# Counting the tokens ahead of each token with two products, and moving three steps before the first tile

## The diff under test

The count in front of a token was one product with a triangular matrix and sixteen with a matrix of ones, one for each tile. Now one product of one column gives the count of each pair of tile and expert, on the partition of that pair; VectorE spreads it over 128 columns (CNTW), and one product with a constant matrix adds the counts of the earlier tiles to the triangular product. VectorE makes the places before the fifth block's taps, not behind them. The first tile's head stands ahead of the decay products (`pair`), and the loads of the first expert rows, with their wait for the scatters, stand behind the second tile's `sort_rows`. Two constant matrices are loaded more.

```diff
-N_CONST = C_REACH + 5
+C_BEFORE = C_REACH + 5
+N_CONST = C_BEFORE + 2
...
+            *((k % EXPERTS == t % EXPERTS) & (k // EXPERTS < t // EXPERTS + n * TILES) for n in range(2))]
...
-CHUNKS = {"rank": (1, 0),
+CHUNKS = {"rank": (2, 0),
...
-    steps = first[:5] + [("sort", 0, 0), ("rank", 0, 0)] + first[5:9] + [("pair", 0, 0)] + first[9:] + [
-        ("flush", 0, ORDER[-1]), ("head", 0, 0), ("turn", 0, 0)]
+    steps = first[:5] + [("sort", 0, 0), ("rank", 0, 0)] + first[5:9] + [("head", 0, 0), ("pair", 0, 0)] + first[9:] + [
+        ("flush", 0, ORDER[-1]), ("turn", 0, 0)]
...
@@ sp_step
                 if kind == "head":
                     sort_rows(t)
-                if kind == "head" and t == 0:
+                if kind == "head" and t == 1:
                     sp.wait_ge(routed, 1)
                     sp.wait_ge(scattered, 16 * TILES)
                     for k in range(WSLOTS):
                         load_rows(k)
...
@@ act_step, head
+                    if t == 0:
+                        act.wait_ge(sp_chain, SP_OPS)
...
@@ pe_step, rank
-                    bank = bank_a(a)
                     pe.wait_ge(hot_ready, 1)
-                    nc.tensor.matmul(bank[:, 0:TE + EXPERTS], lhsT=CONST[:, C_TRI, :], rhs=HOTX, start=True, stop=False)
-                    for c in range(TILES):
-                        one = HOT[:, c * EXPERTS:(c + 1) * EXPERTS]
-                        to = bank[:, (c + 1) * EXPERTS:TE + EXPERTS].rearrange("p (t e) -> p t e", e=EXPERTS)
-                        ins = nc.tensor.matmul(to, lhsT=CONST[:, C_ONE, :],
-                                               rhs=one.unsqueeze(1).to_broadcast([P, TILES - c, EXPERTS]),
-                                               start=False, stop=(c == TILES - 1))
-                    ins.then_inc(a_written, 1)
+                    nc.tensor.matmul(bank_a(a)[:, 0:1], lhsT=HOT, rhs=CONST[:, C_ONE, 0:1], start=True,
+                                     stop=True).then_inc(a_written, 1)
+                    to = bank_a(a + 1)[:, 0:TE + EXPERTS]
+                    nc.tensor.matmul(to, lhsT=CONST[:, C_TRI, :], rhs=HOTX, start=True, stop=False)
+                    pe.wait_ge(a_moved, a + 1)
+                    earlier = CONST[:, C_BEFORE:, :].rearrange("p m t -> p (m t)")[:, 0:TE + EXPERTS]
+                    nc.tensor.matmul(to, lhsT=CNTW, rhs=earlier, start=False, stop=True).then_inc(a_written, 1)
...
@@ vector
             tt(by_expert(HOT), over_tiles(IOTAF), over_experts(FIRST_OF), ALU.is_equal).then_inc(hot_ready, 1)
+            rank = AT["rank", 0, 0][0]
+            dve.wait_ge(a_written, rank + 1)
+            nc.vector.tensor_copy(CNTW, bank_of_a(rank)[:, 0:1].to_broadcast([P, P])).then_inc(a_moved, 1)
...
             for i in ORDER[:AHEAD - 1]:
                 conv_silu(0, i)
-            dve_step(*STEPS[AHEAD])
-
-            rank = AT["rank", 0, 0][0]
-            dve.wait_ge(a_written, rank + 1)
-            counted = bank_of_a(rank)
+
+            dve.wait_ge(a_written, rank + 2)
+            counted = bank_of_a(rank + 1)
...
             nc.vector.tensor_copy(POS[:, :], POSF).then_inc(routed, 1)
+            dve_step(*STEPS[AHEAD])
```

More of the change, by code:

```diff
@@ L114, in constant_matrices @@
         reach.append((k >> lev == of >> lev) & (k <= of))
-    mats = [k == t, *within, k >= 0 * t, k < t, *masks, *np.split(np.concatenate(reach, axis=1), 5, axis=1)]
+    mats = [k == t, *within, k >= 0 * t, k < t, *masks, *np.split(np.concatenate(reach, axis=1), 5, axis=1),
+            *((k % EXPERTS == t % EXPERTS) & (k // EXPERTS < t // EXPERTS + n * TILES) for n in range(2))]
     return np.stack([m.astype(np.float32) for m in mats], axis=1)
@@ L131 @@
 CUT = [0, 2, 5, 8]
-CHUNKS = {"rank": (1, 0), "conv": (0, 1), "flush": (0, 0), "pair": (3, 0), "head": (1, 1), "norm": (0, 0),
+CHUNKS = {"rank": (2, 0), "conv": (0, 1), "flush": (0, 0), "pair": (3, 0), "head": (1, 1), "norm": (0, 0),
           "sort": (0, 0), "mid": (0, PAIRS + 2), "turn": (1, 0), "tail": (1, 0),
@@ L222, in mixer_moe_kernel @@
     STEPS, AT, A_END, D_END = schedule()
-    FIRST = STEPS.index(("pair", 0, 0, *AT["pair", 0, 0]))
+    FIRST = STEPS.index(("head", 0, 0, *AT["head", 0, 0]))
     A_P1 = 3 * GROUPS
@@ L264, in mixer_moe_kernel @@
         ZERO = sb("ZERO", XW)[:, :]
-        ARENA_COLS = 44300
+        ARENA_COLS = 44040
         ARENA = sb("ARENA", ARENA_COLS)
@@ L342, in mixer_moe_kernel @@
         HOT = HOTX[:, 0:TE]
+        CNTW = part(P)
         IOTA, IOTAF = part(EXPERTS), part(EXPERTS)
@@ L1400, in _ @@
             tt(R1, R1, HOT, ALU.mult).then_inc(a_moved, 1)
-            dve.wait_ge(a_moved, rank + 1)
+            dve.wait_ge(a_moved, rank + 2)
             link(nc.vector.reduce_sum(POSF, by_expert(R1), AX.X))
             nc.vector.tensor_copy(POS[:, :], POSF).then_inc(routed, 1)
+            dve_step(*STEPS[AHEAD])
             for n, s in enumerate(STEPS[AHEAD + 1:]):
```

## The program it belongs to

```python
xn = _layernorm(x)
s = mixer(xn)        # in_proj, causal conv of 4 taps + silu, 64 heads of 8, state 128, gated norm, out_proj
g = _silu(ffn(xn))   # below
x = x + s * g

# ffn
route = jax.nn.sigmoid(x @ router_w)            # 8 experts
max_ind = jnp.argmax(route, axis=1)
max_prob = jnp.take_along_axis(route, max_ind[:, None], axis=1)
for e in range(num_experts):
    mask = (max_ind == e)[:, None]
    h = jax.nn.silu(x @ gate_w[e]) * (x @ up_w[e])
    out = out + jnp.where(mask, h @ down_w[e], 0.0)
out = out * max_prob
```

## Baseline

| stretch (us) | length | PE busy | DVE busy | ACT busy | POOL busy | granted clock |
|---|---|---|---|---|---|---|
| 36 to 49 | 13 | 8.52 | 10.46 | 10.28 | 0.00 | 0.87 |
| 49 to 57 | 8 | 7.02 | 7.17 | 6.10 | 3.11 | 1.00 |
| 57 to 66 | 9 | 6.36 | 3.92 | 4.90 | 6.72 | 0.81 |
| 66 to 77 | 11 | 6.51 | 6.60 | 6.22 | 8.81 | 1.00 |
| 77 to 90 | 13 | 9.74 | 9.99 | 1.25 | 11.26 | 0.74 |
| 100 to 110 | 10 | 3.50 | 6.59 | 2.80 | 5.90 | 0.59 |
| 200 to 400 | 200 | 194.15 | 142.31 | 89.69 | 107.43 | 1.00 |
| 400 to 446 | 46 | 27.90 | 31.48 | 12.41 | 29.97 | 0.82 |

### Its profile

The page is one execution under the profiler, slowest core; times in us unless marked ns, Lnnn a source line. Parts: engine busy times, 40 slices in busy tenths (PEclk is TensorE's granted clock), DMA queues, the critical chain, the costliest instruction groups (busy, mean ns, idle before and its releaser), DMA issues. The chain is left out here.

```text
span 446.2 us, 7146 instructions
## 1 busy us (share of the span) xinstructions
PE 380.4 (85%) x2296; PEld 312.1 (70%) x2296; DVE 306.1 (69%) x616; ACT 191.1 (43%) x474; POOL 227.1 (51%) x284
## 2 busy tenths in 40 slices
PE   0885965774999999988999999998999999999453
PEld 0653643634878797957788968877788899999442
DVE  5736956766849385969757467879764667584696
ACT  1335865162272634363363553453455332533511
POOL 3200178875354190744655561907382655937980
PEclk9999889785999999999999999999999999999786
DMA  8960025582344756734664545754675656967934
GB/s 280 309 154 0 13 107 177 165 302 76 109 142 145 240 182 210 252 107 165 200 192 173 183 176 182 224 154 150 219 230 204 193 201 196 317 194 260 255 119 142
DMA packets 56469, 81.40 MB, mean 182 GB/s; under 512 B 5136, under 2 KB 34832, under 8 KB 56304
## 3 DMA queue, kind: packets, MB, share of 16 engines
q1 hardware_dynamic: 54560, 75.82, 53.8%
q0 software_dynamic: 1872, 5.13, 3.1%
HBM read 64.37 MB, written 16.56 MB: 181 GB/s over the span
## 5 line engine op out<-in xcount | busy, mean ns | idle before, releaser
L1064 PEld LDWEIGHTS BANK<-ARENA 128*128 128x128 f32 x736 | 87.7, 197 | 19.3 <-ACT ARENA L900 7.1
L1064 PE MATMUL BANK<-ARENA 128*128 128x128 f32 x736 | 89.0, 281 | 12.5 <-ACT ARENA L900 6.8
L633 POOL TENSOR_TENSOR ARENA<-ARENA 128x512 f32<-128x512 f32 x64 | 83.0, 1308 | 3.8
L1197 DVE SCALAR_TENSOR_TENSOR ARENA<-BANK,CONVC,ARENA 128x511 f32<-128x511 f32 (+2 forms) x72 | 53.7, 748 | 38.5 <-ACT ARENA L749 21.4
L706 POOL DMA_INDIRECT gate_rows<-ARENA x23 | 22.8, 989 | 108.4 <-DVE ARENA L1313 60.4
L966 PE MATMUL BANK<-ARENA,W_MAIN 128*128 128x512 f32 x160 | 74.7, 613 | 0.0
L1018 PE MATMUL BANK<-ARENA 128*128 128x128 f32 x384 | 50.1, 289 | 10.5 <-POOL ARENA L633 9.9
L1018 PEld LDWEIGHTS BANK<-ARENA 128*128 128x128 f32 x384 | 48.7, 203 | 12.8 <-issue 9.1
L966 PEld LDWEIGHTS BANK<-ARENA,W_MAIN 128*128 128x128 f32 x160 | 31.0, 200 | 34.9 <-issue 34.9
L1119 DVE TENSOR_TENSOR ARENA<-ARENA,BANK 128x256 f32<-128x256 f32 (+1 forms) x110 | 49.4, 449 | 6.8 <-POOL ARENA L674 2.9
L1119 DVE TENSOR_TENSOR BANK<-BANK,ARENA 128x512 f32<-128x512 f32 x62 | 42.9, 693 | 3.8 <-ACT ARENA L913 3.8
(11 more groups left out here) (126 smaller groups left out, 621.1 us busy)
## 6 DMA issues: line engine op xcount, KB each, us to landing
ARENA<-source_rows SPq DMA_DIRECT2D x96, 144.0 KB, 3.3
ARENA<-in_w_gate SPq DMA_DIRECT2D x23, 512.0 KB, 3.9
ARENA<-in_w_up SPq DMA_DIRECT2D x23, 512.0 KB, 4.8
ARENA<-in_w_down SPq DMA_DIRECT2D x23, 512.0 KB, 5.8
source_rows<-ARENA SPq DMA_DIRECT2D x16, 288.0 KB, 3.9
ARENA<-in_x SPq DMA_DIRECT2D x8, 512.0 KB, 6.1
ARENA<-x_by_expert SPq DMA_DIRECT2D x23, 129.0 KB, 5.5
ARENA<-gate_rows SPq DMA_DIRECT2D x4, 512.0 KB, 8.7
```

Source lines behind the costliest of these rows:

```text
L633: nc.gpsimd.tensor_tensor(out=rows, in0=E2[par][:, slot, :].unsqueeze(1).to_broadcast([P, HD, HEADS]), in1=rows, op=ALU.mult).then_inc(x_s ...
L1064: ins = nc.tensor.matmul(bank[:, f * P:(f + 1) * P], lhsT=WEXP[:, slot, at:at + P], rhs=FXT[par][:, j, :], start=(j == 0), stop=(j == DK - 1))
L1197: ins = nc.vector.scalar_tensor_tensor(out=acc[:, off:], in0=bank[:, 0:GW - off], scalar=CONVC[:, blk, j:j + 1], in1=acc[:, off:], op0=ALU ...
```

## Timing with the edit

The kernel now needs 0.6% less time.

The changed kernel takes 447.23 us, the median of 20 runs (446.10 to 449.43), and the kernel before 450.14 us (20 runs, 446.64 to 452.82): a ratio of 0.994, 95% interval 0.9921 to 0.9959, so 0.4 to 0.8% faster. Its profiled execution took 447.91 us, its span is 446.1 us.

What follows compares the result with a forecast made beforehand. GpSimd was taken to set the pace before the first tile, and nearly always busy TensorE behind the first expert product. 2.9 us saved less 0.9 added, net 2.0, plus 0.2 made 2.2 us: predicted 447.8 us, range 446.0 to 449.7.

Steps and rivals of the forecast that it cites:

- an earlier start of tile 0: Before the first tile, GpSimd's scatters start right behind POS; earlier POS brings tile 0 forward, 2.2 us in all.
- the forecast sum of 2.2 us: On the chain before tile 0: net 2.0 us from earlier POS, plus 0.2 us from the earlier first head.
- Taking the taps out from in front of POS: On VectorE, the fifth block's taps and a gating move behind POS: 2.9 us less in front of it.
- the way over TensorE and back: Ahead of POS, VectorE waits for the one-column product and spreads its counts: 0.9 us added.
- the wait that decides where they count: In tile 0, VectorE stands 2.91 us until GpSimd's scatters, sources and own tokens are done.
- the two crossings: Part of the 0.9 us added ahead of POS: some 0.3 us, beside 0.28 for the product and 0.29 for a pass.
- the new place of the first head: Ahead of tile 0, sorted rows come sooner, taking a 0.2 us wait on the chain away.
- the decay rates: On VectorE, they come about 0.9 us later but have room until the scatters end.
- The products saved: On TensorE before POS, fifteen fewer products are worth nothing alone, since they ran beside VectorE's other work.
- The way to the other side: Moved taps and slower products push convolutions 4 us; tile 0 ends 1.1 us later, 451.2 us; slower by over 0.2%: 0.09.
- that the shift reaches the end: From tile 0 through the first expert product, TensorE nearly always busy behind it, so the start's shift should reach the end.

## Afterwards

### Why the prediction was right

It forecast 447.8 us and a gain by an earlier start of tile 0; 447.2 us were measured, and the start of tile 0 moved by what was forecast. (450.09 less the forecast sum of 2.2 us is 447.9; the forecast is a tenth below its own sum.)

**The main cause.** Times are counted from the moment HOT is complete. VectorE writes POS, the places of the tokens, 1.9 us earlier (8.0 us from the end of HOT to GpSimd's first scatter, against 9.9), and tile 0's sorted rows are there when the scatters are done. So GpSimd ends tile 0's own tokens earlier, and VectorE's first addition of tile 0 begins 39.0 and 38.9 us behind HOT in two traces, against 41.2 and 41.3 us in two of the three traces of the kernel before and 42.8 in the third, in which TensorE's granted clock stayed at its lower level. The forecast was 2.2 us; measured are 2.2 to 2.4 against those two.

**The terms.** Taking the taps out from in front of POS was put at 2.9 us and the way over TensorE and back at 0.9 us. With the taps alone put back, POS is complete 10.51 us behind HOT in place of 7.69, so the first is 2.8 us. The trace shows 0.91 us for the second: VectorE stands 0.70 us for the one-column product, and the copy behind it takes up 0.21 us before the next instruction. Both terms were right to a tenth, and so was the wait that decides where they count, that for GpSimd in tile 0: 2.92 us, as before. The second was right by luck in its parts: the product took 0.56 us at the lower clock and not 0.28, and what was put down for the two crossings, 0.3 us, was 0.14.

**The step that was sized wrongly: how the gain divides.** The prediction gave the new place of the first head 0.2 us on the chain, the wait for rows that the trace showed, and the whole rest to the places. With the head and the loads behind it put back alone and the places left early, the kernel took 1.0018 of the time before: the scatters ended 1.9 us earlier and GpSimd then stood 2.96 us for tile 0's sorted rows. With the taps put back alone and the head left early, it took 1.0003. In the kernel before, GpSimd waited 0.18 us in one trace, 0.31 in another and not at all in the third for tile 0's rows, so the scatters and the rows reached it within some tenths of a us of each other. So neither half of the change, each with the two products in it, gains anything, and both together gain 2.9 us. The sum came out right because the change moved both. A wait of 0.2 us says how far the second path is behind the first; it does not say what it is worth to move the second one.

A second term hides in this. The prediction let the decay rates come 0.9 us later and called that free, since they had room until the scatters end. With the early head that holds, since the head stands ahead of the decay products then. With the head put back behind them its store was issued 26.6 us behind HOT, against 24.2 in the kernel before, and tile 0 was reached 1.4 us later than there. So part of what putting the head back cost is this delay, and not only the rows' old place.

**The products saved** were called worth nothing alone, because they ran beside VectorE's other work. With the two products alone the kernel took 1.0015 of the time before, so that was right. The reason holds only where the clock rises in time: in one trace of the kernel before, the granted clock stayed at 0.50 while the seventeen products ran, they took 7.4 us in place of 5.6 us, and VectorE stood 1.85 us for them. Nor are they without use to the rest: with the seventeen put back and all else changed, the first scatter came 9.9 us behind HOT again, since VectorE then waits 2.83 us for them where it did the taps before, and the kernel took 1.0040 of the time before (1.0010 to 1.0070), slower than expected and not explained. Four products that kept the clock up ahead of the seventeen, in the kernel before, gained nothing in the median (1.0002, 0.9974 to 1.0030).

**The way to the other side**, that the moved taps and slower products use up the 2.91 us that VectorE waits in tile 0, did not come: the wait stayed at 2.92 us. It was the right place to look for a limit, though. With POS made 2.2 to 2.4 us earlier still, by putting the gatings and the list of experts behind it, 0.71 us of the wait is left.

**The step that held only in part: that the shift reaches the end.** The prediction let the earlier tile 0 reach the first expert product undiminished. That product starts 62.1 and 62.3 us behind HOT in the two traces of the changed kernel, against 63.2 and 63.0 in the two traces before in which the clock rose early: 0.8 to 1.1 us earlier, not 2.2. It ends 1.5 to 2.0 us earlier (68.0 and 67.6 against 69.6 and 69.6), and 3.6 to 4.0 us earlier than in the trace before at the lower clock (71.6). The timelines of the two first traces show what eats a part of it. VectorE (DVE) before, and after, then GpSimd (POOL) after:

```profile
99.25 0.17 DVE L1119 TENSOR_TENSOR ARENA<-ARENA 128x3 f32<-128x3 f32 x1
...
101.67 0.17 DVE L1119 TENSOR_TENSOR ARENA<-ARENA 128x3 f32<-128x3 f32 x1
...
104.70 0.81 DVE L1119 TENSOR_TENSOR ARENA<-ARENA 128x3 f32<-128x3 f32 x1
```

```profile
98.39 0.54 DVE L1121 TENSOR_TENSOR ARENA<-ARENA 128x3 f32<-128x3 f32 x1
...
101.19 1.14 DVE L1121 TENSOR_TENSOR ARENA<-ARENA 128x3 f32<-128x3 f32 x1
...
105.18 0.17 DVE L1121 TENSOR_TENSOR ARENA<-ARENA 128x3 f32<-128x3 f32 x1
```

```profile
97.64 1.27 POOL L636 TENSOR_TENSOR ARENA<-ARENA 128x512 f32<-128x512 f32 x1
...
101.04 2.50 POOL L636 TENSOR_TENSOR ARENA<-ARENA 128x512 f32<-128x512 f32 x2
```

An addition of three columns takes 0.17 us when GpSimd rests, and 0.54 and 1.14 us when it falls into a GpSimd multiplication: the first ends at 98.93, with GpSimd's at 98.91. GpSimd gets tile 2's rows at 97.24 now, and at 102.20 in the first trace before, so there only the third addition meets it. The three together take 1.85 us now and 1.15 before, 0.70 us more. VectorE's taps right ahead of them start 1.79 us earlier than before (51.78 us behind HOT against 53.57), and the first expert product 1.10 us earlier: 0.69 us of the lead is lost between the two. In the other two of these traces the three additions take 1.11 us after and 0.49 before, 0.62 us more, and the lead falls by as much, from 1.38 to 0.76 us. So an engine that comes earlier can get into the way of the next one. The Trainium skill says the same on its page "SBUF — State Buffer", section "Who interferes with whom": a VectorE instruction with two inputs in SBUF contends with a GpSimd instruction that reads SBUF, and the one that comes second blocks until the first is done. These traces agree, with the first addition's end at 98.93 right behind the 98.91 of GpSimd's.

**What stays open.** No run moved the additions away from GpSimd, so what they cost in the end was not measured. The difference of the medians, 2.9 us (1.8 to 3.6 us by the ratio's interval), holds 2.2 us, and yet the first expert products end only 1.5 to 2.0 us earlier in like traces. From there to the end of the span the five traces of the two kernels take 332.2 to 335.1 us, so single traces do not place what is between. How often the kernel before runs at the lower clock ahead of its first scatter, and what of the 2.9 us is due to that, is not known either.

### What to carry to other kernels

Where two paths meet at one engine within some tenths of a us, undo each alone before crediting either: here, with either half undone, nothing was left of a gain of 0.6%. Look also at what the undoing itself delays: with the first head put back, its rows came later than they had in the kernel before. A chain from the first scatter on to a stage that is always busy is worth clearing of everything that can be done behind it: with the bias addition beside the product, and the gatings and the list of experts behind POS, the kernel took 444.8 us, 2.9 us less than the change in the same runs. And where TensorE waits some microseconds right ahead of the chain's products, a few products that fill the wait are worth a try: with six of them the first expert products took 3.84 us in place of 6.38, and the kernel 442.4 us; that this is faster than without them is not shown beyond the noise.

### What the hardware showed that was not expected

- The clock came back at different times after the same work. In one execution of the kernel before, PE was busy from 43.5 us on and was granted the upper level from about 47 us; in another it was busy from 45.0 us on, and the clock stayed at 0.50 through 55 us. The same seventeen products took 5.6 and 7.4 us.
- The first expert products stand behind 5.7 to 7.7 us of idle PE, and take 5.2 to 6.7 us in all traces without the filling, 3.84 us with it. The Trainium skill, page "TensorE: Matmul & The Clock Gate", section "Part 1: The HAM clock gate (the "warmup" mystery)", has the throttled clock as the default that activity releases; the run with the filling agrees, with the granted clock at 1.00 from 92 to 110 us, against 0.64 in the wait and 0.58 in the products (98 to 104.7 and 104.7 to 111.2 us) of the same kernel without it.
